# Stores of groups 0 to 39 issued by GpSimd one group at a time, the later ones by SyncE, and a ring of 32 groups instead of 28

## The chip, the cores and the metric

The kernel runs on the 8 cores of one Trainium2 chip. Each core gets 2 of the 16 batch entries and works alone; there is no traffic between cores. The metric is the device time of the slowest core, in microseconds (us), the median of several runs. Engines are named as in the profile: PE (TensorE), DVE (VectorE), ACT (ScalarE), POOL (GpSimd), SP (SyncE, which here only issues transfers).

## The reference

For an input `x` of shape (16, 256, 128, 128) in fp32, each set of 8 channels of one entry (a group of 8 images of 128x128) is normalised over all its elements, passed through a two-dimensional DCT, and added to the input:

```python
def _gn(v, G=32, eps=1e-5):
    g = v.reshape(B_, G, C_ // G, H_, W_)
    m = jnp.mean(g, axis=(2, 3, 4), keepdims=True)
    s = jnp.var(g, axis=(2, 3, 4), keepdims=True)
    return ((g - m) / jnp.sqrt(s + eps)).reshape(v.shape)
...
y = jnp.einsum('bchw,vw->bchv', x, Wx)       # Wx, Wy: 128x128 DCT matrices
out = jnp.einsum('bchv,kh->bckv', y, Wy)
...
x = x + _L0_conv_ref(_gn(x))
```

A core has 64 groups of 0.52 MB each, so it reads 33.5 MB and writes 33.5 MB.

## The kernel before

Everything is placed by hand on five engines with semaphores; there is no scheduler. A group g is a tile of 128 partitions (the image rows) by 1024 columns (8 images of 128). Groups live in `x_ring`, a ring of RING = 28 slots: a group is loaded into its slot, is changed there in place (the residual is added), and is stored from it. The slot is free for group g + 28 once the store of group g has landed.

Each engine runs a loop over steps g = 0 to 63:

- **PE**: `stage1(g)` multiplies the images by the DCT matrix into `t_ps` (either fp32 matmuls, line 717, or three fp16 products, lines 696 to 698), and `stage2(g - 2)` does the second multiplication into `y_ps`. `stage2` waits until the residual two groups earlier has been added.
- **DVE**: `bn_stats` (line 377) of groups ahead of the step (18 ahead in the steady part; tables give the number up to step 14), small chains of statistics per batch of 4 or 8 groups, half of the low parts of t (line 452), and `residual(g - 2)` (line 475), which adds the result into `x_ring` and raises the semaphore `added`. The n-th instruction of line 475, counted from 0, is the residual of group n (the last group has two).
- **ACT**: copies out of PSUM (lines 544 to 548), scaled fp16 and fp32 copies of x three groups ahead (lines 559 and 565), roots.
- **POOL**: in step g, in this order: seven small instructions once per batch (`rates`, lines 654 to 666), every second step `take_mean_off` (line 641), `low_of_t(g)` (line 623) and `low_of_x(g + 3)` (line 630) for the groups that the tables STAGE2 and STAGE1 mark with P. PE waits for these low parts before `stage2(g)` and `stage1(g + 3)`.
- **SP**: issues every load and every store. All of them go through one queue, so a transfer is taken up in the order of issue, and SP itself waits (for `added`, for `stored`) in that order.

The part of SP that the change touches:

```python
for g in range(SINGLE_LOADS, RING, PAIR):
    load(g)
for g in range(PAIR - 1, groups - PAIR, PAIR):
    store(g)
    following = g + 1 - 2 * PAIR + RING
    if RING <= following < groups:
        load(following)
```

Loads and stores are of pairs of groups (1 MB); the first four groups and the last two are moved singly or in halves.

Of the kernel before, what the change touches and what calls it, by code (L numbers as in the profile page):

```python
# [33 lines left out]
P = 128  # L34
IMAGES = 8
# [6 lines left out]


PAIR = 2
RING = 28
SINGLE_LOADS = 4
T_BANKS = 3
T_RING = 3
# [4 lines left out]

STAGE2_LAG = 2
X_SPLIT_LEAD = 3

T_GAIN = 64.0
D_GAIN = 64.0
# [73 lines left out]
def build(nc, x, dct_t, out):  # L132
    groups = x.shape[0] * x.shape[1] // IMAGES
# [2 lines left out]
    assert groups % PAIR == RING % PAIR == SINGLE_LOADS % PAIR == 0  # L136
    batch_of = [m for m in range(len(SIZES)) for _ in range(SIZES[m])]
    pairs_in = x.rearrange("b (q c) h w -> (b q) h c w", c=PAIR * IMAGES)
    pairs_out = out.rearrange("b (q c) h w -> (b q) h c w", c=PAIR * IMAGES)
    dc_of_ones = float(dct_rows(P)[0].astype(np.float64).sum() ** 2)  # L140

    def rank(plan, kinds, g):
# [7 lines left out]
    with ExitStack() as ctx:  # L150
# [50 lines left out]
        first_loaded = [sem(f"first_loaded{i}") for i in range(SINGLE_LOADS)]  # L201
        first_half_loaded = sem("first_half_loaded")
        loaded = [sem(f"loaded{i}") for i in range(RING // PAIR)]
        stored = [sem(f"stored{i}") for i in range(RING // PAIR)]
        dct_loaded = sem("dct_loaded")
        dct_halves = sem("dct_halves")
        ones_done = sem("ones_done")
# [16 lines left out]
        added = sem("added")  # L224
# [83 lines left out]

        @block.sync
        def _(sp):  # L310
            def load(g):
                s = g % RING // PAIR
                if inside(g - RING):

                    sp.wait_ge(stored[s], g // RING * 16)
                sp.dma_start(  # L316
                    x_ring[:, s * PAIR:(s + 1) * PAIR, :].rearrange("p g (i w) -> p (g i) w", w=P),
                    pairs_in[g // PAIR],
                ).then_inc(loaded[s], 16)

            def load_part(g, first, images, signal):
                i = g % PAIR * IMAGES + first
                sp.dma_start(  # L323
                    x_ring[:, g, first * P:(first + images) * P].rearrange("p (i w) -> p i w", w=P),
                    pairs_in[g // PAIR][:, i:i + images, :],
                ).then_inc(signal, 16)

            def store(g):
                s = g % RING // PAIR

                sp.wait_ge(added, g + 1)
                sp.dma_start(
                    pairs_out[g // PAIR],
                    x_ring[:, s * PAIR:(s + 1) * PAIR, :].rearrange("p g (i w) -> p (g i) w", w=P),
                ).then_inc(stored[s], 16)

            def store_part(g, first, images):
                s, i = g % RING // PAIR, g % PAIR * IMAGES + first
# [6 lines left out]
                sp.dma_start(  # L345
                    pairs_out[g // PAIR][:, i:i + images, :],
                    x_ring[:, g % RING, first * P:(first + images) * P].rearrange("p (i w) -> p i w", w=P),
                ).then_inc(stored[s], 16)

            sp.dma_start(dct[:, :], dct_t).then_inc(dct_loaded, 16)  # L350
            load_part(0, 0, IMAGES // 2, first_half_loaded)
            load_part(0, IMAGES // 2, IMAGES // 2, first_loaded[0])
            for g in range(1, SINGLE_LOADS):
                load_part(g, 0, IMAGES, first_loaded[g])
            for g in range(SINGLE_LOADS, RING, PAIR):
                load(g)
            for g in range(PAIR - 1, groups - PAIR, PAIR):
                store(g)

                following = g + 1 - 2 * PAIR + RING  # L360
                if RING <= following < groups:
                    load(following)
            store_part(groups - 2, 0, IMAGES)
            store_part(groups - 1, 0, IMAGES // 2)
            store_part(groups - 1, IMAGES // 2, IMAGES // 2)

            for s in range(RING // PAIR):
                stores = len(range(s, groups // PAIR, RING // PAIR))
                sp.wait_ge(stored[s], (stores + (2 if s == (groups // PAIR - 1) % (RING // PAIR) else 0)) * 16)

        @block.vector
        def _(dve):
# [242 lines left out]
        @block.gpsimd  # L615
        def _(pool):
            def low_of_t(g):

                pool.wait_ge(t_copied, BANKS * (g + 1))
                if inside(g - SPLIT_RING):  # L620

                    pool.wait_ge(y_done, g + 1 - SPLIT_RING)
                nc.gpsimd.tensor_tensor(tl[:, g % SPLIT_RING, :], t_full[:, t_slot(g), :], th[:, g % SPLIT_RING, :],  # L623
                                        ALU.subtract).then_inc(t_low_by_pool, 1)

            def low_of_x(g):
                k, full = x_slot(g), rank(STAGE1, BY_POOL, g) % X_FULL_RING

                pool.wait_ge(x_high_done, rank(STAGE1, (BY_VECTOR, BY_POOL), g) + 1)
                nc.gpsimd.tensor_tensor(xl[:, k, :], x_full[:, full, :], xh[:, k, :],  # L630
                                        ALU.subtract).then_inc(x_low_by[BY_POOL], 1)

            def take_mean_off(g):
                first, s = g + 1 - PAIR, (g + 1 - PAIR) % RING
                corners = x_ring[0:1, s:s + PAIR, 0:COLS:P]
                shift = dc_shift[0:1, first:first + PAIR].unsqueeze(2).broadcast_to([1, PAIR, IMAGES])

                pool.wait_ge(*rates_step_done(batch_of[g], RATES))

                pool.wait_ge(t_done, BANKS * (g + 1))  # L640
                nc.gpsimd.tensor_tensor(corners, corners, shift, ALU.add).then_inc(mean_off, 1)

            def rates(m, step):
                those = slice(STARTS[m], STARTS[m] + SIZES[m])
                i = inverse[:, 0, those]
                if step == 0:

                    pool.wait_ge(*chain_step_done(m, CHAIN))
                else:

                    pool.wait_ge(*rates_step_done(m, step))

                if step == 0:
                    last = nc.gpsimd.tensor_tensor(inverse_squared[:, those], i, i, ALU.mult)
                elif step == 1:
                    last = nc.gpsimd.tensor_tensor(near_one[:, those], var[:, 0, those], inverse_squared[:, those], ALU.mult)
                elif step == 2:
                    last = nc.gpsimd.tensor_scalar(slack[:, those], near_one[:, those], -0.5, 1.5, ALU.mult, ALU.add)
                elif step == 3:
                    last = nc.gpsimd.tensor_tensor(rstd[:, those], slack[:, those], i, ALU.mult)  # L660
                elif step == 4:
                    last = nc.gpsimd.tensor_scalar(scale_back[:, those], root[:, 1, those], 1.0 / D_GAIN, None, ALU.mult)
                elif step == 5:
                    last = nc.gpsimd.tensor_tensor(undo[:, those], rstd[:, those], scale_back[:, those], ALU.mult)
                elif step == 6:
                    last = nc.gpsimd.tensor_tensor(dc_shift[:, those], mean_shift[:, those], rstd[:, those], ALU.mult)
                last.then_inc(rates_done, 1)

            def keep_rows(k, g, which):

                row, gain = ((row_sum, 1.0 / COLS), (row_spread, 1.0 / PARTS))[which]

                pool.wait_ge(rows_passed, k + 1)
                nc.gpsimd.tensor_scalar(part_stats[:, g, :, 1 + which], row[:, g:g + 1].broadcast_to([P, PARTS]),
                                        gain, None, ALU.mult).then_inc(rows_kept, 1)

            nc.gpsimd.memset(ones[:, :], 1.0).then_inc(ones_done, 1)
            for g in range(groups):
                for place in range(2):
                    for k, of, which in passes_at((g, place)):  # L680
                        keep_rows(k, of, which)
                for m in range(len(SIZES)):
                    if rates_at(m) == g:
                        for k in range(RATES):
                            rates(m, k)
                if g % PAIR == PAIR - 1:
                    take_mean_off(g)
                if STAGE2[g] == BY_POOL:
                    low_of_t(g)
                if inside(g + X_SPLIT_LEAD) and STAGE1[g + X_SPLIT_LEAD] == BY_POOL:  # L690
                    low_of_x(g + X_SPLIT_LEAD)

# [96 lines left out]
```

## Time and profile before

| what | value |
|---|---|
| median of 3 runs | 261.29 us (260.39 to 265.38) |
| profiled execution, its own time | 261.31 us |
| its span on the slowest core (core 0) | 258.9 us (other cores 252.8 to 256.5) |
| lying around the span | 2.4 us |
| busy share of the span | PE 82%, DVE 77%, ACT 71%, POOL 61% |
| moved by DMA | 67.62 MB, mean 261 GB/s |
| share of queue 1 (all loads and stores) of the 16 DMA engines | 93.2% |

The span runs from the first to the last instruction of a core. Busy shares are means over the whole span; the stretches differ, so the rows further down are cut by stretch. The DMA share of a stretch can be slightly over 1 because packets that overlap a border or each other are all counted.

### The profile page before, as it was taken

To read this page: it belongs to the slowest core of one execution; us is meant where nothing else is said; L and a number is where in the kernel's file an instruction comes from. 1 tells how busy PE (TensorE), PEld (TensorE's weight loads), DVE (VectorE), ACT (ScalarE), POOL (GpSimd) and SP (SyncE) were. 2 spreads that over 40 slices of the span, in tenths; PEclk is the share of its full clock that TensorE was granted. 3 is DMA by queue.
4 is the path that set the end of the run, shared out by engine and by line. 5 is a ranking of instruction groups with operands and counts; after the bars stand their busy time and mean duration, and the time that the engine had idled before them with its cause. 6 is when DMAs were issued, how large, how long until landed. Compare 5 with 4: busy or idle time off the path is not lost.

```text
span 258.9 us, 7040 instructions; the slowest of 8 cores (252.8 to 258.9 us)
## 1 busy us (share of the span) xinstructions
PE 212.0 (82%) x2836; PEld 206.9 (80%) x2836; DVE 199.8 (77%) x335; ACT 183.2 (71%) x277; POOL 157.0 (61%) x169
## 2 busy tenths in 40 slices
PE   6648885999950989996989969869999999798970
PEld 6548884999950989896989869769999999797860
DVE  1548759999733879987988897689999987775890
ACT  3204782676990289985998879958899999899610
POOL 0002651276995066894879777767789777969500
PEclk9858799999996599997999999979999999999995
DMA  5999899999999999999999999999999967454588
GB/s 156 232 254 273 230 257 252 281 284 276 176 296 305 306 300 295 287 300 273 321 292 267 320 304 302 297 311 306 298 309 335 276 182 204 137 172 137 168 238 237
DMA packets 86272, 67.62 MB, mean 261 GB/s; under 512 B 1120, under 2 KB 70880, under 8 KB 86240
## 3 DMA queue, kind: packets, MB, share of 16 engines
q1 hardware_dynamic: 86240, 67.18, 93.2%
q8 instruction: 22, 0.36, 0.6%
q14 instruction: 10, 0.08, 0.1%
HBM read 33.62 MB, written 33.55 MB: 259 GB/s over the span
## 4 chain that ended last, share of the span: by engine, by line
DMA 34%; DVE 16%; ACT 13%; PE 13%; issue 10%; SPq 8%; POOL 2%; DVEq 0%; ACTq 0%; POOLq 0%
DMA x_ring<-x_dram 22%; DMA out_dram<-x_ring 12%; DVE x_ring L475 6%; DVE part_stats L377 6%; SPq L316 6%; ACT th L546 5%; PE t_ps L717 4%; ACT xh L559 3%; ACT x_full L565 3%; DVE tl L452 2%; SPq L323 2%; PE y_ps L696 2%; PE y_ps L698 2%; PE y_ps L697 2%; ACT t_full L548 2%
## 5 line engine op out<-in xcount | busy, mean ns | idle before, releaser
L377 DVE BATCH_NORM_STATS2 part_stats<-x_ring 128x6 f32<-128x512 f32 x124 | 79.0, 680 | 30.5 <-DMA x_ring<-x_dram 30.5
L696 PE MATMUL y_ps<-dh,th 128*128 128x128 f16 x464 | 83.6, 223 | 11.8 <-DVE x_ring L475 10.3
L698 PE MATMUL y_ps<-dh,tl 128*128 128x128 f16 x464 | 83.6, 223 | 0.0
L697 PE MATMUL y_ps<-dl,th 128*128 128x128 f16 x464 | 83.6, 223 | 0.0
L630 POOL TENSOR_TENSOR xl<-x_full,xh 128x1024 f16<-128x1024 f32 x34 | 72.5, 2133 | 18.3 <-ACT x_full L565 18.3
L623 POOL TENSOR_TENSOR tl<-t_full,th 128x1024 f16<-128x1024 f32 x31 | 66.1, 2134 | 23.6 <-ACT t_full L548 23.6
L475 DVE SCALAR_TENSOR_TENSOR x_ring<-y_ps,undo,x_ring 128x1024 f32<-128x1024 f32 (+1 forms) x59 | 73.7, 1254 | 6.9 <-PE y_ps L698 6.4
L717 PE MATMUL t_ps<-dct,x_ring 128*128 128x128 f32 x480 | 67.2, 294 | 13.3 <-DVE tl L452 9.1
L717 PEld LDWEIGHTS t_ps<-dct,x_ring 128*128 128x128 f32 x480 | 61.5, 205 | 15.0 <-issue 11.2
L696 PEld LDWEIGHTS y_ps<-dh,th 128*128 128x128 f16 x464 | 47.5, 102 | 12.2 <-issue 10.6
L546 ACT ACTIVATE th<-t_ps,inverse 128x512 f16<-128x512 f32 x48 | 32.9, 692 | 28.2 <-PE t_ps L717 25.6
L696 PE MATMUL t_ps<-dh,xh 128*128 128x128 f16 x272 | 48.4, 221 | 3.5 <-DVE tl L452 3.5
L697 PE MATMUL t_ps<-dl,xh 128*128 128x128 f16 x272 | 48.3, 220 | 0.0
L698 PE MATMUL t_ps<-dh,xl 128*128 128x128 f16 x272 | 48.2, 220 | 0.0
L697 PEld LDWEIGHTS y_ps<-dl,th 128*128 128x128 f16 x464 | 46.4, 100 | 0.2
L698 PEld LDWEIGHTS y_ps<-dh,tl 128*128 128x128 f16 x464 | 46.5, 100 | 0.0
L546 ACT ACTIVATE th<-t_ps 128x512 f16<-128x512 f32 x68 | 39.4, 616 | 5.1 <-PE t_ps L698 5.0
L559 ACT ACTIVATE xh<-x_ring,inverse 128x1024 f16<-128x1024 f32 x34 | 39.7, 1167 | 0.2 <-DVE inverse L432 0.2
L565 ACT ACTIVATE x_full<-x_ring,inverse 128x1024 f32<-128x1024 f32 x34 | 39.6, 1164 | 0.0
L452 DVE SCALAR_TENSOR_TENSOR tl<-t_ps,th 128x512 f16<-128x512 f32 x48 | 30.7, 682 | 5.5 <-ACT th L546 5.0
L696 PEld LDWEIGHTS t_ps<-dh,xh 128*128 128x128 f16 x272 | 26.9, 99 | 4.7 <-DVE tl L452 4.7
L548 ACT ACTIVATE t_full<-t_ps,inverse 128x512 f32<-128x512 f32 x42 | 28.9, 689 | 0.0
(48 smaller groups left out, 177.4 us busy)
## 6 DMA issues: line engine op xcount, KB each, us to landing
out_dram<-x_ring SPq DMA_DIRECT2D x31, 1024.0 KB, 9.9
x_ring<-x_dram SPq DMA_DIRECT2D x3, 512.0 KB, 8.8
x_ring<-x_dram SPq DMA_DIRECT2D x2, 256.0 KB, 4.0
out_dram<-x_ring SPq DMA_DIRECT2D x1, 512.0 KB, 5.8
out_dram<-x_ring SPq DMA_DIRECT2D x2, 256.0 KB, 5.2
x_ring<-x_dram SPq DMA_DIRECT2D x30, 0.5 KB, 11.2
dct<-dct_dram SPq DMA_DIRECT2D x1, 64.0 KB, 2.1
```

What stands on the lines that cost most here:

```text
L377: nc.vector.bn_stats(into[:, bank, :], x_ring[:, g % RING, bank * BANK:(bank + 1) * BANK]).then_inc(bn_done, 1)
L452: nc.vector.scalar_tensor_tensor(out=tl[:, g % SPLIT_RING, cols], in0=t_ps[n % T_BANKS][:, :], scalar=1.0 / D_GAIN if split(g) else invers ...
L475: return nc.vector.scalar_tensor_tensor(out=x_ring[:, g % RING, cols], in0=y_ps[g % 2][:, cols], scalar=factor[:, g:g + 1], in1=x_ring[:, ...
L546: last = nc.scalar.activation(high, t_ps[n % T_BANKS][:, :], ACT.Identity, scale=gain)
L559: last = nc.scalar.activation(xh[:, k, :], x_ring[:, g % RING, :], ACT.Identity, scale=scale)
L565: last = nc.scalar.activation(x_full[:, full % X_FULL_RING, :], x_ring[:, g % RING, :], ACT.Identity, scale=scale)
L623: nc.gpsimd.tensor_tensor(tl[:, g % SPLIT_RING, :], t_full[:, t_slot(g), :], th[:, g % SPLIT_RING, :], ALU.subtract).then_inc(t_low_by_poo ...
L630: nc.gpsimd.tensor_tensor(xl[:, k, :], x_full[:, full, :], xh[:, k, :], ALU.subtract).then_inc(x_low_by[BY_POOL], 1)
L696: nc.tensor.matmul(into, high, dh[:, :], start=first, stop=False, skip_group_check=True)
L697: nc.tensor.matmul(into, high, dl[:, :], start=False, stop=False, skip_group_check=True)
L698: return nc.tensor.matmul(into, low, dh[:, :], start=False, stop=True, skip_group_check=True)
L717: last = nc.tensor.matmul(into, x_ring[:, g % RING, image], dct[:, :], start=first, stop=True, skip_group_check=True)
```

## The change

POOL issues the stores of groups 0 to 39, each a single group (0.5 MB): `store(g - 4)` stands in step g, behind `take_mean_off` and ahead of `low_of_t`. SP no longer stores in between loads: it issues all loads in order, each from group 32 on behind a wait for the two POOL stores that free the slots, and then the stores of groups 40 to 63, singly. Each slot has its own semaphore for stores by POOL and for stores by SP. The ring has 32 slots. What PE, DVE and ACT do, and their order, is as before.

```diff
-RING = 28
+RING = 32
...
+POOL_STORES = 40
+STORE_LAG = 4
...
-        stored = [sem(f"stored{i}") for i in range(RING // PAIR)]
+        stored_by_pool = [sem(f"stored_by_pool{i}") for i in range(RING)]
+        stored_by_sync = [sem(f"stored_by_sync{i}") for i in range(RING)]
...
-            for g in range(SINGLE_LOADS, RING, PAIR):
-                load(g)
-            for g in range(PAIR - 1, groups - PAIR, PAIR):
-                store(g)
-
-                following = g + 1 - 2 * PAIR + RING
-                if RING <= following < groups:
-                    load(following)
-            store_part(groups - 2, 0, IMAGES)
+            for g in range(SINGLE_LOADS, groups, PAIR):
+                load_pair(g)
+            for g in range(POOL_STORES, groups - 1):
+                store_part(g, 0, IMAGES)
             store_part(groups - 1, 0, IMAGES // 2)
             store_part(groups - 1, IMAGES // 2, IMAGES // 2)
...
+            def store(g):
+
+                pool.wait_ge(added, g + 1)
+                pool.dma_start(
+                    groups_out[g],
+                    x_ring[:, g % RING, :].rearrange("p (i w) -> p i w", w=P),
+                ).then_inc(stored_by_pool[g % RING], 16)
...
                 if g % PAIR == PAIR - 1:
                     take_mean_off(g)
+                if 0 <= g - STORE_LAG < POOL_STORES:
+                    store(g - STORE_LAG)
                 if STAGE2[g] == BY_POOL:
                     low_of_t(g)
```

On POOL, steps 21 to 23 read as follows before: `take_mean_off` (L641), `low_of_x(24)` (L630), `low_of_t(22)` (L623), `take_mean_off`, `low_of_t(23)`.

```order
L641 TENSOR_TENSOR x_ring<-x_ring,dc_shift 1x16 [waits t_done,rates_done]
L630 TENSOR_TENSOR xl<-x_full,xh 128x1024 [waits x_high_done]
L623 TENSOR_TENSOR tl<-t_full,th 128x1024 [waits y_done,t_copied]
L641 TENSOR_TENSOR x_ring<-x_ring,dc_shift 1x16 [waits t_done,rates_done]
L623 TENSOR_TENSOR tl<-t_full,th 128x1024 [waits y_done,t_copied]
```

The same three steps after, where the same instructions have the lines 634, 623 and 616:

```order
L634 TENSOR_TENSOR x_ring<-x_ring,dc_shift 1x16 [waits t_done,rates_done]
L673 DMA out_dram<-x_ring 128x8x128 [waits added]
L623 TENSOR_TENSOR xl<-x_full,xh 128x1024 [waits x_high_done]
L673 DMA out_dram<-x_ring 128x8x128 [waits added]
L616 TENSOR_TENSOR tl<-t_full,th 128x1024 [waits y_done,t_copied]
L634 TENSOR_TENSOR x_ring<-x_ring,dc_shift 1x16 [waits t_done,rates_done]
L673 DMA out_dram<-x_ring 128x8x128 [waits added]
L616 TENSOR_TENSOR tl<-t_full,th 128x1024 [waits y_done,t_copied]
```

One store stands in each step, ahead of the low parts of that step.

On SP, from the fifth group's load on, before: 12 loads of pairs, two stores of pairs, and then load and store in turn.

```order
L316 DMA x_ring<-x_dram 128x16x128 x12
L332 DMA out_dram<-x_ring 128x16x128 [waits added] x2
L316 DMA x_ring<-x_dram 128x16x128 [waits stored0]
L332 DMA out_dram<-x_ring 128x16x128 [waits added]
L316 DMA x_ring<-x_dram 128x16x128 [waits stored1]
```

And after, the start and, behind the dots, the end of the loads:

```order
L321 DMA x_ring<-x_dram 128x16x128 x14
L321 DMA x_ring<-x_dram 128x16x128 [waits stored_by_pool1,stored_by_pool0]
L321 DMA x_ring<-x_dram 128x16x128 [waits stored_by_pool3,stored_by_pool2]
...
L321 DMA x_ring<-x_dram 128x16x128 [waits stored_by_pool31,stored_by_pool30]
L339 DMA out_dram<-x_ring 128x8x128 [waits added] x23
```

Groups 28 to 31 are loaded without any wait, and no store of SP stands ahead of a load.

## Rows read from the trace of the kernel before

**Rows 1.** The page, the span in 40 slices of 6.5 us

```profile
POOL 0002651276995066894879777767789777969500
DMA  5999899999999999999999999999999967454588
GB/s 156 232 254 273 230 257 252 281 284 276 176 296 305 306 300 295 287 300 273 321 292 267 320 304 302 297 311 306 298 309 335 276 182 204 137 172 137 168 238 237
```

**Rows 2.** SP's issues in order of time: start, length (us), number

```profile
39.59 14.36 SPq L316 DMA_DIRECT2D x_ring<-x_dram  x4
54.00 8.16 SPq L332 DMA_DIRECT2D out_dram<-x_ring  x2
65.36 0.71 SPq L316 DMA_DIRECT2D x_ring<-x_dram  x1
...
70.18 4.00 SPq L316 DMA_DIRECT2D x_ring<-x_dram  x1
...
184.89 3.01 SPq L316 DMA_DIRECT2D x_ring<-x_dram  x1
```

**Rows 3.** DVE around the long stop; in brackets idle before, and its releaser

```profile
68.53 1.23 DVE L475 SCALAR_TENSOR_TENSOR x_ring<-y_ps,undo,x_ring 128x1024 f32<-128x1024 f32 x1
...
74.78 2.47 DVE L377 BATCH_NORM_STATS2 part_stats<-x_ring 128x6 f32<-128x512 f32 x4 [3.83 <-DMA x_ring<-x_dram]
82.05 1.29 DVE L377 BATCH_NORM_STATS2 part_stats<-x_ring 128x6 f32<-128x512 f32 x2 [4.80 <-DMA x_ring<-x_dram]
83.25 1.27 DVE L475 SCALAR_TENSOR_TENSOR x_ring<-y_ps,undo,x_ring 128x1024 f32<-128x1024 f32 x1
```

**Rows 4.** Residuals (line 475) by stretch: us, busy (count), clock, DMA share, GB/s

```profile
0.00:83.20 83.20, 13.95 (x11) 0.89 0.97 251
83.20:120.60 37.40, 14.02 (x11) 0.91 1.03 291
120.60:189.70 69.10, 25.41 (x20) 0.95 1.05 303
189.70:245.80 56.10, 22.94 (x18) 1.00 0.72 209
```

**Rows 5.** All engines by stretch: PE, PEld, DVE, ACT, POOL, clock, DMA, GB/s

```profile
84.00:189.00 105.00, 94.02 (x1320) 92.36 (x1321) 91.78 (x153) 84.70 (x127) 74.38 (x67) 0.94 1.04 299
190.00:215.00 25.00, 24.56 (x383) 24.21 (x381) 22.95 (x38) 24.61 (x35) 21.16 (x20) 1.00 0.94 273
```

**Rows 6.** Waits from 84 to 189 us: total, times, longest

```profile
DVE part_stats L377 <- DMA x_ring<-x_dram: 9.4, 9, 2.0
```

**Rows 7.** POOL alone, steps 7 to 15 and 16 to 43

```profile
48.00:81.00 33.00, 26.81 (x30) 0.98 1.04 264
81.00:189.00 108.00, 74.50 (x68) 0.93 1.04 299
```

**Rows 8.** Lengths of SP's issues, in ns: shortest, median, longest

```profile
L332 SPq DMA_DIRECT2D out_dram<-x_ring x31: 372/2845/4875, 54.0 to 249.5; - x31
L323 SPq DMA_DIRECT2D x_ring<-x_dram x5: 419/509/3778, 1.2 to 3.4; - x5
```

**Rows 9.** The page, POOL's costliest instruction

```profile
L630 POOL TENSOR_TENSOR xl<-x_full,xh 128x1024 f16<-128x1024 f32 x34 | 72.5, 2133 | 18.3 <-ACT x_full L565 18.3
```

**Rows 10.** DVE's residual of group 21; POOL in steps 15 and 25

```profile
115.00 1.27 DVE L475 SCALAR_TENSOR_TENSOR x_ring<-y_ps,undo,x_ring 128x1024 f32<-128x1024 f32 x1
...
78.84 0.21 POOL L641 TENSOR_TENSOR x_ring<-x_ring,dc_shift 1x16 f32<-1x16 f32 x1
...
121.86 0.22 POOL L641 TENSOR_TENSOR x_ring<-x_ring,dc_shift 1x16 f32<-1x16 f32 x1 [2.97 <-PE t_ps L717]
```

**Rows 11.** The page, issues: KB each, median us to landing

```profile
out_dram<-x_ring SPq DMA_DIRECT2D x31, 1024.0 KB, 9.9
x_ring<-x_dram SPq DMA_DIRECT2D x30, 0.5 KB, 11.2
```

**Rows 12.** Waits over the span, the only one of PE for POOL's low parts

```profile
PE y_ps L696 <- POOL tl L623: 1.5, 1, 1.5
```

More of the change, by code:

```diff
@@ L138, in build @@
     pairs_in = x.rearrange("b (q c) h w -> (b q) h c w", c=PAIR * IMAGES)
-    pairs_out = out.rearrange("b (q c) h w -> (b q) h c w", c=PAIR * IMAGES)
+    groups_in = x.rearrange("b (q c) h w -> (b q) h c w", c=IMAGES)
+    groups_out = out.rearrange("b (q c) h w -> (b q) h c w", c=IMAGES)
     dc_of_ones = float(dct_rows(P)[0].astype(np.float64).sum() ** 2)
@@ L310, in _, with load_pair @@
         def _(sp):
-            def load(g):
-                s = g % RING // PAIR
+            def load_pair(g):
+                s = g % RING
                 if inside(g - RING):
-                    sp.wait_ge(stored[s], g // RING * 16)
+                    sp.wait_ge(stored_by_pool[s], g // RING * 16)
+                    sp.wait_ge(stored_by_pool[s + 1], g // RING * 16)
                 sp.dma_start(
-                    x_ring[:, s * PAIR:(s + 1) * PAIR, :].rearrange("p g (i w) -> p (g i) w", w=P),
+                    x_ring[:, s:s + PAIR, :].rearrange("p g (i w) -> p (g i) w", w=P),
                     pairs_in[g // PAIR],
-                ).then_inc(loaded[s], 16)
+                ).then_inc(loaded[s // PAIR], 16)
             def load_part(g, first, images, signal):
-                i = g % PAIR * IMAGES + first
                 sp.dma_start(
                     x_ring[:, g, first * P:(first + images) * P].rearrange("p (i w) -> p i w", w=P),
-                    pairs_in[g // PAIR][:, i:i + images, :],
+                    groups_in[g][:, first:first + images, :],
                 ).then_inc(signal, 16)
[L328 to L335, printed above, removed]
             def store_part(g, first, images):
-                s, i = g % RING // PAIR, g % PAIR * IMAGES + first
                 if first + images < IMAGES:
@@ L345, in store_part @@
                 sp.dma_start(
-                    pairs_out[g // PAIR][:, i:i + images, :],
+                    groups_out[g][:, first:first + images, :],
                     x_ring[:, g % RING, first * P:(first + images) * P].rearrange("p (i w) -> p i w", w=P),
-                ).then_inc(stored[s], 16)
+                ).then_inc(stored_by_sync[g % RING], 16)
             sp.dma_start(dct[:, :], dct_t).then_inc(dct_loaded, 16)
@@ L354, in _ @@
                 load_part(g, 0, IMAGES, first_loaded[g])
-            for g in range(SINGLE_LOADS, RING, PAIR):
-                load(g)
-            for g in range(PAIR - 1, groups - PAIR, PAIR):
-                store(g)
-                following = g + 1 - 2 * PAIR + RING
-                if RING <= following < groups:
-                    load(following)
-            store_part(groups - 2, 0, IMAGES)
+            for g in range(SINGLE_LOADS, groups, PAIR):
+                load_pair(g)
+            for g in range(POOL_STORES, groups - 1):
+                store_part(g, 0, IMAGES)
             store_part(groups - 1, 0, IMAGES // 2)
             store_part(groups - 1, IMAGES // 2, IMAGES // 2)
-            for s in range(RING // PAIR):
-                stores = len(range(s, groups // PAIR, RING // PAIR))
-                sp.wait_ge(stored[s], (stores + (2 if s == (groups // PAIR - 1) % (RING // PAIR) else 0)) * 16)
+            for s in range(RING):
+                by_pool = len(range(s, POOL_STORES, RING))
+                by_sync = sum(g % RING == s for g in range(POOL_STORES, groups)) + (1 if s == (groups - 1) % RING else 0)
+                if by_pool > 0:
+                    sp.wait_ge(stored_by_pool[s], by_pool * 16)
+                if by_sync > 0:
+                    sp.wait_ge(stored_by_sync[s], by_sync * 16)
         @block.vector
```

## The prediction

> **What bounds the kernel now.** I read the 40 slices first. The DMA engines are full from 6 us to about 205 us and then drop to half [rows 1]. So there are two regimes, and the counts of residuals tell how fast groups pass in each. From 83.2 to 189.7 us 31 groups pass in 106.5 us, 3.44 us each, at 291 to 303 GB/s [rows 4]; a group is 1.05 MB of load and store, which at 303 GB/s is 3.46 us: the transfers set the pace. From 189.7 us on 18 groups pass in 56.1 us, 3.12 us each, with the DMA engines at 0.72; there PE and ACT are busy 24.6 of 25 us [rows 5], so they set the pace.
>
> Ahead of both lies one long stop. The residual of group 10 starts at 68.53 us, that of group 11 at 83.25 us [rows 3]: 14.7 us for a group. DVE idles 3.83 and 4.80 us until loads land, and the data it waits for are groups 28 to 30, needed in its step 12. SP's queue shows why they are late: SP is held up in issuing the first 28 groups until 54.0 us, although residuals were ready long before; only then does it issue the first two stores, and the load of groups 28 and 29 waits for the first to land (issued 65.36 us), that of 30 and 31 for the second (70.18 us, used at 82.05 us) [rows 2, 3].
>
> The end follows from the last load. It is issued at 184.89 us [rows 2] and lands some 11 us later [rows 11], at 196 us; the span ends 63 us after that, which is the compute of the groups whose statistics had waited, at 3.12 us each.
>
> **Part 1, the ring and the free order of loads: a gain of 9 us, if nothing else were in the way.** Groups 28 to 31 need no store any more. By 83.2 us the core has moved 251 GB/s x 83.2 us = 20.9 MB [rows 4], 16.8 of loads and 4.1 of stores. Afterwards the loads to group 31 share the engines with POOL's first eight stores (4.2 MB), which start about 20 us earlier than SP's did. If all eight get through first, the bytes are the same and only the slice at 176 GB/s is saved (6.5 us at 176 instead of about 280: 2.4 us) [rows 1]; if half of them do, 2.1 MB less at 280 GB/s is another 7.5 us. I take 6 us between 2.4 and 9.9.
>
> Further on, the last load now needs the stores of groups 0 to 31 and not 0 to 35: four groups less ahead of it, 2.1 MB at 303 GB/s, 6.9 us; together with the slice saved, 9.3 us. DVE's waits for loads in the steady part are 9.4 us in all [rows 6], and the other engines leave room: DVE is busy 91.8 of 105 us there, PE 94.0 [rows 5]. The chain of both (the stop gone, then a pace between 3.12 and 3.44) is thus limited by the transfers to about 9 us. The single stores move the same bytes; on SP 24 issues instead of 14 at the end cost nothing, as SP then has no load behind it and the shortest issues take 0.4 us [rows 8] against 3.12 us per group.
>
> **Part 2, the wait that is added on POOL: nothing.** In step g POOL waits for the residual of group g - 4. Behind that wait stand the low parts of the step, and behind those PE. In step 25 POOL reaches the place at 122.1 us and the residual of group 21 was done at 116.3 us [rows 10], 5.8 us earlier. Only in step 15 would it have waited (POOL is there at 79.0 us [rows 10], the residual of group 11 ends at 84.5 us [rows 3]), which is the stop of part 1. What the place costs is that a store leaves some 5 us after its residual; 4 more slots are 14 us at 3.44 us per group, which covers it.
>
> **Part 3, the issue of a store by POOL: the term that decides.** 40 stores go to POOL; the first three fall into time before 48 us in which POOL is mostly idle [rows 1], 37 into steps 7 to 43. Before, POOL does these steps in 141 us, 48 to 189, of which 26.8 + 74.5 = 101.3 us are busy [rows 7]. With x us per store it becomes 101.3 + 37x. An engine that sets the pace reached 98% here (ACT, 24.6 of 25 us) [rows 5]; I take 96% for POOL, since each batch also makes it wait for its rates. It then ends step 43 at 48 + (101.3 + 37x) / 0.96.
>
> No row has a transfer issued by POOL. From below, SP's own issue of a half-megabyte group with room in the queue takes 0.42 to 0.51 us, and the shortest of a pair 0.37 us [rows 8]; less is excluded, as the instruction must at least be sent. From above, I take the costliest thing that POOL does to a tile of the same shape, 2.13 us [rows 9]; the store goes over 128x8 pieces of 512 bytes, 1024 in all. The ends give:
> - x = 0.42: 116.8 / 0.96 = 122 us, step 43 ends at 170 us; not binding, part 1 rules.
> - x = 0.69: step 43 ends at 180 us, just as early as part 1 allows.
> - x = 0.92: 189 us, as before.
> - x = 1.1: 142.0 / 0.96 = 148 us, 196 us, 7 us later.
> - x = 2.13: 180.1 / 0.96 = 188 us, 236 us, 47 us later.
>
> I take 1.1 us. SP's 0.5 us is work of a dedicated queue; on POOL the issue is an instruction that the engine itself carries out, piece by piece, so I set it nearer to the 2.13 us row: half of it, since that one reads two operands and writes a third over 1024 columns, and a store only writes a list for 1024 pieces. The 20 groups after step 43 have no store on POOL and run as before (70 us to the end).
>
> On this the Trainium skill, "DMA: Bandwidth & Descriptors", section "Latency and other measured facts", says that a transfer issued by GpSimd sends its first byte after about 1 us, spent in the software that writes the descriptors, against 0.6 us from SyncE. As an estimate from that page, 1.0 us per store would put step 43 at 192 us and the time at 264 us. No run here shows it yet. The same page's section "Rules for kernel authors" speaks against the change: spreading transfers over issuing engines doesn't give bandwidth and only saves the issuer's time.
>
> **Sum.** Part 1 gives at most 9 us; part 3 makes POOL the later of the two, at +7 us. Span 258.9 + 7 = 266 us; with the 2.4 us around it 268.3 us. The profiled execution's 261.31 us is the median, so nothing is to be shifted. Forecast: 268 us.
>
> **Rivals.**
> 1. The issue is cheap (x under 0.7). POOL keeps its slack: for it speaks that POOL is idle 39.7 of 141 us. Then part 1 rules: 261.3 - 9 = 252 us, between 250 and 255.
> 2. Both meet (x from 0.7 to 0.9): 252 to 261 us.
> 3. The issue costs well over 1.6 us: 1024 pieces, each written by software. At 1.6 us POOL needs 160.5 / 0.96 = 167 us, 26 us more: 287 us; at 2.13 us 308 us. It decides from x = 1.06, where the loss passes 2%. For it speaks that a small instruction on POOL already takes 0.2 us without any list [rows 10]; against it, nothing in the rows.
> 4. The change gives nothing: the DMA engines, fed from two queues, serve POOL's stores so early that the loads to group 31 land no sooner, and the steady pace stays at 303 GB/s. The stop stays, less 2.4 us: 259 us.
>
> **How the numbers follow.** Within 2% (5.2 us) a measurement can hardly tell this kernel from no change. By x: the forecast's case, POOL setting the pace with 0.9 to 1.6 us, 0.40 (261 to 287 us; a quarter of it within 2%); rival 1, 0.25; rival 2, 0.15 (a third faster by over 2%, which begins at x = 0.79); rival 3, 0.15; rival 4, 0.05, of which 0.02 within 2% and 0.03 slower, should the two queues disturb each other. Faster 0.25 + 0.05 = 0.30; within 2% 0.10 + 0.10 + 0.02 = 0.22; slower 0.30 + 0.15 + 0.03 = 0.48. The range takes in rival 1 from below, 249 us, and x up to 2.0 us from above (175.3 / 0.96 = 183 us, 42 us more: 303), cut to 300 us. The likeliest case's own range is 261 to 287 us.
>
> **What would show it.** The gap between two POOL instructions with a store between them gives x directly. If the forecast is right, POOL's idle time from step 7 to 43 consists only of these issues, the waits "PE for POOL" on the low parts appear, which are 1.5 us before [rows 12], and the DMA engines get gaps between 80 and 190 us. The stop between residuals 10 and 11 should be gone and no bn_stats should wait for a load after 80 us. If POOL's waits are again for ACT and DMA stays at 1.0, rival 1 holds. Wrong would be the forecast if x is under 0.8 us, or if POOL's stores take so much of the DMA engines before 75 us that the loads fall behind.

## The result, and the profile after

The changed kernel takes 265.99 us (median of 4 runs, 265.41 to 267.22) against 261.36 us of the kernel before: a ratio of 1.022, 95% interval 1.015 to 1.028. It is slower by about 4.6 us; the interval lies above 1, but not wholly above a loss of 2%. In some executions, of every kernel here, the cores of one die run behind the others and the time is longer; the ratios, and the times given with the experiments, leave these out, and without them the changed kernel takes 265.5 us. The forecast was 268 us.

The page of the changed kernel is of core 7, the slowest (265.4 us). Its line of 40 slices, the DMA queues and the issues answer to [rows 1], [rows 11] and [rows 9]:

```profile
POOL 0002763783499979889998999899999877969500
DMA  5989999999998999999999999999999696666688
GB/s 151 248 231 267 260 277 338 316 232 327 254 265 230 264 266 272 279 282 266 328 288 301 263 276 329 295 303 265 336 317 266 176 221 162 161 162 159 162 220 177
...
q1 hardware_dynamic: 45136, 46.21, 64.1%
q0 software_dynamic: 5760, 20.97, 26.3%
...
L673 POOL DMA_DIRECT2D out_dram<-x_ring x40 | 36.5, 913 | 6.2 <-DVE x_ring L468 4.7
...
out_dram<-x_ring POOLq DMA_DIRECT2D x40, 512.0 KB, 10.0
...
x_ring<-x_dram SPq DMA_DIRECT2D x30, 0.5 KB, 18.3
```

POOL now shows 8 or 9 in every slice but one from the 12th to the 31st. The stores that it issues (L673) occupy it for 913 ns each. They land after 10.0 us, as before, although each is half as large, and the loads land after 18.3 us instead of 11.2 [rows 11].

The rest is read on core 0 (260.7 us), the core of the rows before. First the stretches, cut at the starts of the residuals of groups 11, 43 and 60 (line 468 now); before, the cuts were 83.2, 193.7 and 245.8 us:

```profile
0.00:83.20 83.20, 13.95 (x11) 0.90 0.95 270
83.20:196.40 113.20, 40.86 (x32) 0.97 0.98 296
196.40:249.40 53.00, 21.67 (x17) 1.00 0.62 172
```

The same two later stretches in the kernel before:

```profile
83.20:193.70 110.50, 40.72 (x32) 0.94 1.04 299
193.70:245.80 52.10, 21.66 (x17) 1.00 0.70 202
```

Group 11 comes at the same moment, 83.2 us; 32 groups then take 2.7 us longer, the last 17 groups 0.9 us longer. Core 0 was the latest of the eight at group 11 before (77.3 to 83.2 us), so the medians of the eight cores say more: the start of group 11 goes from 80.3 to 83.0 us, groups 11 to 43 from 109.7 to 113.3 us, groups 43 to 60 from 52.1 to 52.9 us, and what follows from 13.3 to 11.9 us. The first two, 2.7 and 3.6 us, are more than the whole loss.

DVE in the first of these stretches, changed kernel, core 0:

```profile
55.99 2.47 DVE L370 BATCH_NORM_STATS2 part_stats<-x_ring 128x6 f32<-128x512 f32 x4 [3.12 <-DMA x_ring<-x_dram]
60.34 1.29 DVE L370 BATCH_NORM_STATS2 part_stats<-x_ring 128x6 f32<-128x512 f32 x2 [1.88 <-DMA x_ring<-x_dram]
61.55 1.27 DVE L468 SCALAR_TENSOR_TENSOR x_ring<-y_ps,rstd,x_ring 128x1024 f32<-128x1024 f32 x1
...
76.13 1.23 DVE L468 SCALAR_TENSOR_TENSOR x_ring<-y_ps,undo,x_ring 128x1024 f32<-128x1024 f32 x1
...
83.31 1.27 DVE L468 SCALAR_TENSOR_TENSOR x_ring<-y_ps,undo,x_ring 128x1024 f32<-128x1024 f32 x1
```

The rows with L468 are groups 6, 10 and 11. The long stop of [rows 3] between groups 10 and 11 has shrunk from 14.7 to 7.2 us, but group 10 comes 7.6 us later than before (76.1 instead of 68.5 us) and group 6 already 5 us later: the stop has not gone, it has been spread over earlier steps, in which DVE now waits for loads. What the queues moved between 34 and 62 us shows why. Before:

```profile
q1 hardware_dynamic: 4583, 7.47, 99.0%
...
x_ring<-x_dram SPq DMA_DIRECT2D x5, 0.5 KB, 11.4
```

After:

```profile
q1 hardware_dynamic: 2777, 5.52, 69.1%
q0 software_dynamic: 627, 2.31, 30.2%
...
x_ring<-x_dram SPq DMA_DIRECT2D x6, 0.5 KB, 17.2
```

POOL's stores, in a queue of their own (`q0`), got 30% of the DMA engines' time in this stretch, and a load that was issued in it landed after 17.2 us instead of 11.4. Nothing waits for those stores before group 32 is loaded.

On this the Trainium skill, "DMA: Bandwidth & Descriptors", section "Queues, rings and completion order", says that each DMA engine takes turns between the queue rows for which it has work. The trace agrees: a store of POOL does not stand behind the megabytes of loads that SP has queued, but moves beside them, with the 30% just read.

After 84 us, on core 0, the waits are (POOL's own busy time in two stretches first, which answers to [rows 7]):

```profile
48.00:81.00 33.00, 26.54 (x302) 26.21 (x301) 23.39 (x42) 20.93 (x34) 23.57 (x31) 0.90 1.01 300
81.00:193.00 112.00, 94.67 (x1348) 91.38 (x1348) 95.41 (x157) 89.05 (x135) 108.83 (x103) 0.97 0.98 296
```

```profile
PE y_ps L699 <- POOL tl L616: 10.4, 8, 2.4
DVE x_ring L468 <- POOL x_ring L634: 6.7, 4, 3.6
```

From 81 to 193 us POOL (the last pair of numbers ahead of the clock) is busy 108.8 of 112 us, 97%. PE waits 10.4 us for POOL's low parts; before, 1.5 us in the whole span [rows 12]. DVE's waits for loads, 9.4 us before [rows 6], are gone here. So on this core, and on five others, POOL has taken the place of the transfers as the bound. On cores 6 and 7, which end last in this execution and set its time, both bind. This is core 7 from 90 to 190 us:

```profile
DVE part_stats L370 <- DMA x_ring<-x_dram: 13.1, 7, 3.0
PE y_ps L699 <- POOL tl L616: 3.2, 3, 1.9
```

They reach group 11 last, at 85.7 and 86.2 us, and take as long as the others from there to group 43 (113.1 and 113.3 us).

### The profile page after: what moved, and what is told of

The parts are those of the page before. It is cut to its first block, busy times and chain, and to the rows that moved or that the text cites. A ratio compares the mean times of both kernels' runs of the same rounds, so it can differ in the third digit from the quotient of the medians.

```text
span 265.4 us, 7108 instructions; the slowest of 8 cores (258.9 to 265.4 us)
## 1 busy us (share of the span) xinstructions
PE 216.2 (81%) x2836; PEld 209.9 (79%) x2836; DVE 200.1 (75%) x335; ACT 183.9 (69%) x277; POOL 192.4 (72%) x209
## 3 DMA queue, kind: packets, MB, share of 16 engines
q0 software_dynamic: 5760, 20.97, 26.3%
## 4 chain that ended last, share of the span: by engine, by line
SPq 43%; POOL 20%; issue 9%; PE 8%; DMA 7%; ACT 6%; DVE 4%; DVEq 0%; POOLq 0%; ACTq 0%
SPq L321 41%; POOL tl L616 7%; DMA x_ring<-x_dram 7%; POOL xl L623 6%; POOL out_dram L673 4%; SPq L327 2%; ACT th L539 2%; ACT xh L552 2%; DVE x_ring L468 2%; PE t_ps L720 2%; ACT x_full L558 2%; DVE tl L445 1%; PE y_ps L699 1%; PE y_ps L701 1%; PE y_ps L700 1%
## 5 line engine op out<-in xcount | busy, mean ns | idle before, releaser
L370 DVE BATCH_NORM_STATS2 part_stats<-x_ring 128x6 f32<-128x512 f32 x124 | 79.3, 681 | 35.5 <-DMA x_ring<-x_dram 35.4
L699 PE MATMUL y_ps<-dh,th 128*128 128x128 f16 x464 | 83.5, 223 | 11.0 <-DVE x_ring L468 6.0
L701 PE MATMUL y_ps<-dh,tl 128*128 128x128 f16 x464 | 83.6, 223 | 0.0
L700 PE MATMUL y_ps<-dl,th 128*128 128x128 f16 x464 | 83.5, 223 | 0.0
L468 DVE SCALAR_TENSOR_TENSOR x_ring<-y_ps,undo,x_ring 128x1024 f32<-128x1024 f32 (+1 forms) x59 | 73.8, 1255 | 7.4 <-PE y_ps L701 4.9
L623 POOL TENSOR_TENSOR xl<-x_full,xh 128x1024 f16<-128x1024 f32 x34 | 72.7, 2139 | 8.3 <-ACT x_full L558 7.1
L720 PE MATMUL t_ps<-dct,x_ring 128*128 128x128 f32 x480 | 66.9, 293 | 10.4 <-DVE tl L445 8.2
L720 PEld LDWEIGHTS t_ps<-dct,x_ring 128*128 128x128 f32 x480 | 61.4, 205 | 12.4 <-issue 11.4
L699 PEld LDWEIGHTS y_ps<-dh,th 128*128 128x128 f16 x464 | 47.4, 102 | 12.5 <-POOL tl L616 11.9
L699 PE MATMUL t_ps<-dh,xh 128*128 128x128 f16 x272 | 49.0, 223 | 3.7 <-DVE tl L445 3.5
L673 POOL DMA_DIRECT2D out_dram<-x_ring x40 | 36.5, 913 | 6.2 <-DVE x_ring L468 4.7
## 6 DMA issues: line engine op xcount, KB each, us to landing
x_ring<-x_dram SPq DMA_DIRECT2D x30, 0.5 KB, 18.3
```

What stands on the lines that cost most here:

```text
L370: nc.vector.bn_stats(into[:, bank, :], x_ring[:, g % RING, bank * BANK:(bank + 1) * BANK]).then_inc(bn_done, 1)
L468: return nc.vector.scalar_tensor_tensor(out=x_ring[:, g % RING, cols], in0=y_ps[g % 2][:, cols], scalar=factor[:, g:g + 1], in1=x_ring[:, ...
L673: pool.dma_start(groups_out[g], x_ring[:, g % RING, :].rearrange("p (i w) -> p i w", w=P),).then_inc(stored_by_pool[g % RING], 16)
L699: nc.tensor.matmul(into, high, dh[:, :], start=first, stop=False, skip_group_check=True)
L700: nc.tensor.matmul(into, high, dl[:, :], start=False, stop=False, skip_group_check=True)
L701: return nc.tensor.matmul(into, low, dh[:, :], start=False, stop=True, skip_group_check=True)
```

## The experiments

All times are medians; a ratio is that of the kernel to the kernel before on the same chip, with its 95% interval. A start of a group is the start of its residual, read from DVE's timeline.

**1. The ring alone.** The kernel before, in which only the ring is changed:

```diff
-RING = 28
+RING = 32
```

> The kernel before with RING = 32 and nothing else: SyncE issues 14 pair loads without a wait and then stores and loads in turn. Theory A (the ring's gain was eaten because POOL's early stores took the DMA engines from the loads, and POOL then set the pace): here no store is taken up before SyncE has issued the load of groups 30 and 31, so that load lands at about 73 us instead of 82 us, the residual of group 11 starts at 74 to 78 us instead of 80 to 83 us, and the last load has 4 stores less ahead of it: 252 to 256 us. Rival B (the ring gives nothing, since the transfers set the pace in any order): 259 to 262 us, with the same stop elsewhere. Rival C (held back stores make the loads from group 32 on late): slower than 264 us.

Measured: 253.0 us, ratio 0.972 (0.961 to 0.984). Its stretches on core 0, cut at groups 11, 43 and 60, and SP's first store:

```profile
0.00:72.50 72.50, 13.94 (x11) 0.93 0.95 263
72.50:182.20 109.70, 40.72 (x32) 0.97 1.03 299
182.20:234.50 52.30, 21.64 (x17) 1.00 0.85 240
```

```profile
29.38 29.95 SPq L316 DMA_DIRECT2D x_ring<-x_dram  x8
59.37 6.81 SPq L332 DMA_DIRECT2D out_dram<-x_ring  x2
```

Group 11 starts at 72.5 us instead of 83.2 us on core 0; the median of the eight cores goes from 80.3 to 72.7 us (71.1 to 75.1), earlier than the 74 to 78 us expected. SP has issued all 14 pair loads of the ring before its first store, so no store stands ahead of them. The gain that the prediction gave to the ring is there, and in the medians all of it lies ahead of group 11: 7.6 us there, and none from group 11 to 43 (109.7 and 109.8 us), where DVE still waits for loads. Theory A held, rivals B and C fell.

**2. POOL's stores with the old ring.** The changed kernel with one line back:

```diff
-RING = 32
+RING = 28
```

> The changed kernel with RING = 28: stores of groups 0 to 39 still by POOL, only the ring undone. Theory A: POOL's issues cost the same, and loads of groups 28 to 31 now wait for POOL's first stores, which leave at about 38 to 47 us and land some 10 us later, so that wait is short; loads have less lead in the steady part. 266 to 270 us. Rival B (ring size is without effect as the transfers bound all): 266 us within 1.5 us. Rival C (ring 32 is what makes the loads hog the engines): under 264 us.

Measured: 266.6 us, ratio 1.024 (1.016 to 1.032). With POOL's stores in place the ring is worth some 1 us, which cannot be told from nothing; the ring that is worth 7 us by itself is worth nothing beside the early stores. Group 11 starts at 83.6 us in the median of the cores (83.0 us in the changed kernel). Theory A and rival B both gave this range, so the run speaks only against C.

**3. A thinner POOL in the changed kernel.** The two large instructions cover half the columns; the upper half of these low parts stays zero.

```diff
-                nc.gpsimd.tensor_tensor(tl[:, g % SPLIT_RING, :], t_full[:, t_slot(g), :], th[:, g % SPLIT_RING, :],
+                nc.gpsimd.tensor_tensor(tl[:, g % SPLIT_RING, 0:BANK], t_full[:, t_slot(g), 0:BANK], th[:, g % SPLIT_RING, 0:BANK],
...
-                nc.gpsimd.tensor_tensor(xl[:, k, :], x_full[:, full, :], xh[:, k, :],
+                nc.gpsimd.tensor_tensor(xl[:, k, 0:BANK], x_full[:, full, 0:BANK], xh[:, k, 0:BANK],
```

> The changed kernel with POOL's two large instructions (low parts of t and x) done over 512 of 1024 columns; the other half of these low parts is left at zero, so this part of the computation is left out. POOL loses about 1.07 us per large instruction, some 43 of them from step 7 to 43, and has ample slack beside its 40 store issues of 0.93 us. Theory A (POOL sets the pace from 90 to 195 us in the changed kernel): 6 to 10 us faster than the changed kernel, 256 to 260 us. Rival D (the transfers set the pace there, POOL's busy time is only beside it): under 2 us faster, 264 to 266 us.

Measured: 261.8 and 262.5 us (two executions). That is some 3.5 us under the changed kernel, between the two expectations. The median core gained more: 253.5 and 255.6 us of span against 260.7 to 262.0 in the changed kernel, 5 to 8 us, so most cores were held by POOL. The slowest core, which sets the time, gained less. That its transfers held it is likely but not shown: the profile is of a third execution, in which the four cores that ended last reached group 11 at 83.5 to 86.2 us and three of the other four at 79.3 to 80.2 us. Group 6 still starts at 57 to 65 us there: POOL's busy time is not what delays the early part.

**4. The control, the same in the kernel before.** The same edit as in 3, in the kernel before.

> The kernel before with the same two POOL instructions over 512 of 1024 columns (the same half of the low parts left out). It is the control for the thin POOL in the changed kernel. Theory A: before, the transfers set the pace until 196 us and PE and ACT after it, so POOL's time is off the path: 259 to 261 us, at most 2 us faster. Rival: a shorter POOL link shortens every kernel: 4 us or more faster.

Measured: 259.0 us, ratio 0.993 (0.989 to 0.998), 2 us faster, 1 us of it in groups 43 to 60 (51.0 instead of 52.1 us). POOL was nearly off the path before.

**5. The first stores held back.** The changed kernel, with

```diff
+HELD_BACK = 10
...
-                if 0 <= g - STORE_LAG < POOL_STORES:
-                    store(g - STORE_LAG)
+                for n in range(POOL_STORES):
+                    if max(n + STORE_LAG, HELD_BACK + n // 2) == g:
+                        store(n)
```

> The changed kernel, in which POOL holds the first stores back: the store of group n stands in step max(n + 4, 10 + n // 2), so the first leaves in step 10 (about 60 us) instead of step 4 (33 us) and from group 12 on all is as in the changed kernel. The number of POOL's issues is the same. If the early stores are what took the DMA engines from the loads of groups 18 to 31 (in the changed kernel the residual of group 6 starts at 58.7 to 62.4 us against 52.2 to 56.8 before), the residual of group 6 is back at 53 to 57 us and that of group 11 comes at 74 to 79 us; POOL, which is the bound from then on, carries on from there, with up to 12 issues crowded into steps 10 to 16: 258 to 263 us. Rival (POOL's issues, not the share of the transfers, delay the early part): residual of group 6 stays at 58 us or later, time 265 us or more.

Measured: 266.9 us, ratio 1.022 (1.017 to 1.027). The stretches on core 0, cut at groups 11, 22 and 43:

```profile
0.00:75.60 75.60, 13.95 (x11) 0.93 0.96 271
75.60:117.20 41.60, 14.01 (x11) 0.88 1.02 310
117.20:191.80 74.60, 26.75 (x21) 0.97 0.99 303
```

The early part did what was expected: group 6 at 53.3 to 55.4 us, group 11 at 74.9 to 78.0 us on the eight cores, with the same number of POOL issues. That shows that it was the early stores which delayed the loads. The time did not follow: groups 11 to 22 took 41.6 us on core 0 (43.5 us in the median of the cores) where the changed kernel takes 36.0 (36.5). Twelve stores are crowded into POOL's steps 10 to 15. On core 0 the queues from 62 to 90 us, and the waits from 75 to 118 us, are:

```profile
q0 software_dynamic: 1499, 5.46, 63.4%
q1 hardware_dynamic: 1828, 3.64, 39.0%
```

```profile
DVE part_stats L371 <- DMA x_ring<-x_dram: 11.2, 5, 3.8
PE y_ps L701 <- POOL tl L617: 5.2, 2, 2.9
```

The stores now take more of the DMA engines than the loads do, and DVE waits 11.2 us for loads; the crowded issues show as PE's 5.2 us for POOL. So most of the delay has moved and not gone. The expectation of 258 to 263 us was wrong.

**6. POOL stores pairs.** The changed kernel with 20 issues of two groups:

```diff
-                pool.wait_ge(added, g + 1)
-                pool.dma_start(
-                    groups_out[g],
-                    x_ring[:, g % RING, :].rearrange("p (i w) -> p i w", w=P),
+                pool.wait_ge(added, g + PAIR)
+                pool.dma_start(
+                    pairs_out[g // PAIR],
+                    x_ring[:, s:s + PAIR, :].rearrange("p g (i w) -> p (g i) w", w=P),
...
-                if 0 <= g - STORE_LAG < POOL_STORES:
-                    store(g - STORE_LAG)
+                if g % PAIR == 1 and 0 <= g - 1 - STORE_LAG < POOL_STORES:
+                    store(g - 1 - STORE_LAG)
```

> The changed kernel with POOL storing pairs: 20 issues of 1 MB (2048 pieces of 512 bytes each) instead of 40 of 0.5 MB. If the 0.91 us of an issue is mostly a fixed price, a pair costs 0.9 to 1.1 us, POOL saves 37 x 0.93 / 2 = 17 us of issue time in steps 7 to 43 and the pace there goes back to the transfers: 258 to 262 us. If it goes by pieces, a pair costs 1.8 us, POOL saves nothing: 265 to 268 us.

Measured: 259.2 us, ratio 0.994 (0.990 to 0.999). POOL's issues:

```profile
L674 POOL DMA_DIRECT2D out_dram<-x_ring x20 | 23.9, 1194 | 2.1 <-issue 1.2 <-DVE x_ring L468 0.7
```

A pair costs 1.19 us, a single group 0.91 us. So an issue is 0.63 us plus 0.28 us per 1024 pieces (worked out from these two), and 20 pairs save 12.6 us of the 36.5 us. Groups 11 to 43 take 106.4 us in the median of the cores (105.0 to 112.3) instead of 113.3; group 11 still starts only at 80.0 to 88.4 us. This takes away a good part of the term of POOL's time and keeps the term of the early stores.

**7. POOL's cost doubled.** An addition over 448 columns behind each store of the changed kernel.

```diff
                 ).then_inc(stored_by_pool[g % RING], 16)
+                pool.wait_ge(extra_done, g + 1)
+                nc.gpsimd.tensor_tensor(extra[:, 1, :], extra[:, 0, :], extra[:, 0, :], ALU.add).then_inc(extra_done, 1)
```

> The changed kernel with an extra POOL instruction behind each store, an addition over 448 columns of a buffer that nobody reads, some 0.95 us each. If POOL's time sets the pace in steps 16 to 43 (28 steps), the time grows by 28 x 0.95 = 27 us to 37 x 0.95 = 35 us: 293 to 301 us. If POOL still had slack worth something, by less: for 0.3 us of slack a step 8 us less. If transfers set the pace: under 5 us, 271 us at most.

Measured: 293.8 us, ratio 1.127 (1.122 to 1.132). Groups 11 to 43 on core 0, and the new instruction:

```profile
81.80:223.20 141.40, 40.97 (x32) 0.92 0.81 243
```

```profile
L680 POOL TENSOR_TENSOR extra<-extra 128x448 f32<-128x448 f32 x40 | 37.8, 944 | 0.9
```

141.4 - 113.2 = 28.2 us more in 32 steps, 0.88 us per step for 0.94 us of POOL: what POOL does there counts nearly in full. It has no slack left.

**8. ACT issues the stores.** The changed kernel with `store(g - STORE_LAG)` in ACT's step g, behind its copies of t, and none on POOL:

```diff
+            def store(g):
+                act.wait_ge(added, g + 1)
+                act.dma_start(
+                    groups_out[g],
+                    x_ring[:, g % RING, :].rearrange("p (i w) -> p i w", w=P),
+                ).then_inc(stored_by_pool[g % RING], 16)
...
                 if inside(g):
                     copy_t(g)
+                if 0 <= g - STORE_LAG < POOL_STORES:
+                    store(g - STORE_LAG)
```

> The changed kernel with the stores of groups 0 to 39 issued by ACT behind its copies of step g, from a queue of its own; POOL issues nothing. It keeps the second queue and the early stores, and takes POOL's issue time away. Theory A has two terms: POOL's issues (gone here) and the early stores' share of the engines (kept). ACT is busy 85 of 105 us in the steady part; at 0.5 us an issue it stays under the 3.4 us of a group: 258 to 262 us, with the residual of group 6 still at 58 us or later. Rival (the second queue itself is what costs, by whichever engine): 265 us or more. If ACT is held up in issuing, as SyncE is for 2.8 us in the median, ACT becomes the bound: over 275 us.

Measured: 267.8 us (two executions), ratio 1.037 (1.031 to 1.042). ACT's issues on core 0, in ns (shortest, median, longest), and the share of its queue from 34 to 62 us:

```profile
L596 ACTq DMA_DIRECT2D out_dram<-x_ring x40: 378/1730/6094, 34.6 to 191.7; - x40
...
q10 hardware_dynamic: 5135, 2.59, 41.2%
```

Group 6 starts at 57.2 to 63.2 us and group 11 at 79.5 to 86.1 us, as with POOL's stores: the early delay comes with early stores in a second queue, whoever feeds it. The 258 to 262 us of theory A were missed, and the time lies in the range of the rival, that the second queue itself costs. But ACT's issues took 1.73 us in the median and up to 6.1 us, against the 0.5 us that the expectation had taken. So this kernel may have lost in ACT's time what it saved in POOL's, and the run is no clean measure of the queue in the steady part; experiment 9 is.

**9. POOL's time without its queue.** The kernel before, and the kernel of experiment 1, each with 40 extra POOL instructions at the place of the stores:

```diff
+EXTRA = 432
...
                 if g % PAIR == PAIR - 1:
                     take_mean_off(g)
+                if 4 <= g < 44:
+                    pool.wait_ge(extra_done, g - 3)
+                    nc.gpsimd.tensor_tensor(extra[:, 1, 0:EXTRA], extra[:, 0, 0:EXTRA], extra[:, 0, 0:EXTRA], ALU.add).then_inc(extra_done, 1)
```

> The kernel before (stores by SyncE in pairs, ring of 28) with one extra POOL instruction of some 0.91 us in each of the steps 4 to 43, at the place where the changed kernel issues its stores; it adds into a buffer that nobody reads. It has POOL's time of the change without its queue. By the prediction's formula POOL would end step 43 at 48 + (101.3 + 37 x 0.93) / 0.96 = 189 us, as before: 260 to 263 us. If POOL can't be packed to 96%, as the changed kernel suggests (residuals 11 to 43 in 113.2 us on core 0 against 110.6), 263 to 266 us.

> The kernel of experiment 1 (ring of 32, all stores by SyncE, 254 us) with the same 40 extra POOL instructions. The residual of group 11 still starts at 71 to 75 us, since SyncE's order is that of experiment 1. If POOL's time is the changed kernel's cost from there on, residuals 11 to 43 take 112 to 115 us instead of 107 to 113, and the time is 257 to 262 us. If the second queue is the larger cost, the time stays at 254 to 256 us.

Measured: on the kernel before 262.1 us, ratio 1.006 (1.000 to 1.012); on the ring of 32, 257.8 us, ratio 0.989 (0.974 to 1.005). The extra instruction and the stretches of the second on core 0, cut at groups 11, 43 and 60:

```profile
L694 POOL TENSOR_TENSOR extra<-extra 128x432 f32<-128x432 f32 x40 | 35.9, 899 | 0.2
```

```profile
0.00:73.80 73.80, 13.93 (x11) 0.93 0.95 257
73.80:186.40 112.60, 40.84 (x32) 1.00 1.05 297
186.40:239.30 52.90, 21.65 (x17) 1.00 0.83 227
```

Beside the changed kernel (83.2, 113.2 and 53.0 us) this splits the loss. From group 11 to 60 the two are alike within 0.7 us: POOL's time explains the slower steady part, with or without the second queue. Up to group 11 they differ by 9.4 us (10.1 us in the medians of the cores). What differs there is who issues the stores, when, singly or in pairs, and in which queue. Experiment 6 rules out the single stores, 8 has the same delay without POOL as issuer, and 5 names the early ones; of this the changed kernel wins back 1.8 us after group 60. The sum in medians: 253.0 us for the ring of 32, 4.8 us for POOL's time makes 257.8, and 7.7 us for the early stores in their own queue makes 265.5 us (the kernel before took 260.9 to 261.3 us beside them). The intervals of the two ratios, up to 4 us to either side, leave the two sizes rough.

**10. A ring of 34.** The kernel before with `RING = 34`.

> The kernel before with RING = 34 and nothing else, one pair more than experiment 1. One more pair of stores drops out ahead of the last load (1.05 MB, 3.5 us at 300 GB/s), but SyncE issues its first store one pair later. DVE's waits for loads after 90 us are still 8 to 11 us in experiment 1, so there is something left to gain: 250 to 254 us. If the later stores hold up the loads from group 34 on: 254 to 257 us.

Measured: 252.8 us, ratio 0.968 (0.954 to 0.981). It beats both kernels, but can't be told from the ring of 32 (0.972, 0.961 to 0.984).

**11. Pairs by POOL, held back.** Experiments 5 and 6 together.

```diff
+                for n in range(0, POOL_STORES, PAIR):
+                    if max(n + 1 + STORE_LAG, HELD_BACK + n // 2) == g:
+                        store(n)
```

> The changed kernel with POOL's stores in pairs (20 issues of 1.19 us, as in the experiment with pairs: 20 us less issue time than 40 of 0.91 us less the longer issue, 12.6 us net) and the first ones held back until step 10 (as in the experiment that held them back, where the residual of group 11 came 7 us earlier but the gain was lost again by group 22, where POOL had its issues crowded). If both terms are right, the early gain survives this time: residual 11 at 75 to 78 us, residual 22 at 111 to 115 us, time 253 to 257 us. If the second queue costs by itself, 259 to 263 us.

Measured: 263.2 us, one execution, where 253 to 257 us were expected, or 259 to 263 us if the second queue costs by itself. The profile is of another execution, of 268.3 us, and weighs little. In it group 11 starts at 73.0 to 79.3 us, nearly as expected, and group 22 at 114.9 to 129.5 us, not 111 to 115; DVE waits 6 to 11 us for loads between 48 and 90 us. Half the issues on POOL did not save the stretch after group 11, which fits the waits for loads read in experiment 5. Which order of loads and late stores would avoid them is left open.

## Why the prediction was right in the end and wrong on the way

The range and the sign held, 268 us against 266.0. But two of its terms were off in opposite directions, and of the signs that it had named for being wrong, one came: POOL's stores took so much of the DMA engines before 75 us that the loads fell behind.

- **Part 1, the early gain of 6 us, failed.** The prediction said that the loads to group 31 and POOL's first eight stores share the engines, and took a middle between all and half of the stores getting through first. Its lower end assumed that the same bytes in any order at least save the gap in the transfers. It looked only at when group 31 lands. The stores also delay groups 18 to 27, for which DVE waits in its steps 6 to 10, and group 11 came at 83.2 us as before on core 0, 2.7 us later in the median of the cores. Experiments 1 and 5 show that a gain is there (7.6 and 3.8 us in the medians of the cores; 10.7 and 7.6 us on core 0, which was late before) when the stores stay away. This is what rival 4 described for the early part, with a chance of 0.05 for the whole.
- **Part 1, the steady part, was right in kind.** DVE's waits for loads after 90 us are gone on six of the eight cores of the profiled execution; on cores 6 and 7, the slowest, 12 to 13 us of them remained.
- **Part 2, the added wait, was nearly right.** POOL waited once for a residual, 3.8 us on core 0, in step 10 and not in step 15, since group 6 was late. That is a part of the price of the late loads.
- **Part 3, POOL as the bound, was right in mechanism and mis-sized.** The term was x = 1.1 us per store; it measured 0.913 us, 0.93 us from start to start with the next instruction. With that the formula gives 48 + (101.3 + 37 x 0.93) / 0.96 = 189 us, no loss. This is the low end of the forecast's own case, beside the second rival, and experiment 9 nearly bears it out on the kernel before: a ratio of 1.006, 1.5 us. The 96% was good (97% between 81 and 193 us). What the formula did not have is that POOL can't start packing at 48 us when the loads are late: it was busy only 23.6 of 33 us up to 81 us, so it ended step 43 some 4 us later. And on a kernel that is otherwise faster the same POOL time costs more: 4.8 us on the ring of 32. The estimate of 1.0 us per store, from the Trainium skill, "DMA: Bandwidth & Descriptors", section "Latency and other measured facts", gave 264 us; the trace has 0.913 us of POOL's time for a store.
- **The sum.** It held only the later of two bounds, so all of its +7 us came from x, which was 0.17 us too high: 37 x 0.17 / 0.96 = 6.6 us. With the measured price the same sum gives no loss. The loss that came, 4.6 us, is there because the early stores made the loads late, so that the ring gained nothing ahead of group 11 and POOL started late, and this the sum did not have. The figure came near by luck: the one error made up for the other.

## What to carry to other kernels

A store that moves to a queue of its own no longer stands behind the queued loads; where nothing needs the store soon and the next step needs the load, that was a loss here, and one queue in the right order did better. Before moving transfers to a computing engine, count its busy time in the stretch that matters, not over the span: POOL was busy 61% of the span but 72% from 48 to 189 us, which left 1.07 us per step, and 0.93 us of it were used up. When a change bundles two edits, cost and try each alone: here the ring alone gives 2.8%, and the other edit takes all of it and some 4.6 us more.

## What the runs showed of the hardware

- Issuing a store from POOL takes 0.913 us for 1024 pieces of 512 bytes and 1.194 us for 2048, so the fixed part is the larger for a single group (0.63 against 0.28 us).
- The queue of POOL's stores shows 5760 packets for 20.97 MB, 3.6 KB each; before, 86240 packets of the one queue carried 67.18 MB, 0.8 KB each. The bytes per second in the steady part did not gain by it: 296 against 299 GB/s.
- The two queues do not share the DMA engines evenly: from 62 to 90 us in experiment 5, on core 0, 1499 packets of POOL's queue carried 5.46 MB and took 63% of the DMA engines' time, 1828 of SP's queue 3.64 MB and 39% (packets that overlap are both counted).
- ACT's issue of the same store took between 0.38 and 6.1 us, SP's issue of it 0.37 us in the median once the loads were out of the way (25 issues, two of them of half a group).

```profile
L673 POOL DMA_DIRECT2D out_dram<-x_ring x40: 887/905/1107, 37.0 to 190.7; - x40
L339 SPq DMA_DIRECT2D out_dram<-x_ring x25: 372/373/1297, 188.3 to 255.7; - x25
```
